# Three of fifteen routed experts split ahead of time and loaded whole; a wait on the query stores moved

## What was changed

- In the self stage GpSimd now also splits the weights of experts 9, 12 and 15, each in three pieces of 128x1024. SyncE loads each raw piece (512 KB), and stores the high and the low piece to a scratch tensor `w_pre`. The loads of the output weights move to the last four-odd groups of that stage, since their buffers are used for the pieces.
- In the expert stage GpSimd only issues two DMAs of 1536 KB each for those three experts, from `w_pre` into the slot. Splits remain for 12 experts. TensorE waits on a second semaphore per tile, whose count it reads from a fourth row of the tile table.
- In the cross stage three blocks of zeros are stored in each middle iteration, where there were two in each but the last; the self stage stores none any more.
- At the start of the cross stage the wait for all stores of the staged queries moves: VectorE takes it behind its first four maxima, ScalarE behind its first four exponentials.

```diff
@@ build_cross, scalar and vector
         for rt in range(RT):
             exps(0, 0, rt)
+        act.wait_ge(stage_out, 32 * (NP + 1))
...
-        dve.wait_ge(stage_out, 32 * (NP + 1))
         for rt in range(RT):
             maxes(0, 0, rt)
+        dve.wait_ge(stage_out, 32 * (NP + 1))
@@ build_self, gpsimd step
+            if g == 3 and has_group(v, last):
+                pre_low(i, 0)
+            if g < 2 and has_before(i, v):
+                pre_low(i - 1, g + 1)
             if ahead(1):
                 norm(u + 1, (v + 1) % 2)
+            if g >= 2 and has_group(v, last):
+                pre_high(i, g - 2)
+            if g == 0 and has_before(i, v):
+                pre_high(i - 1, 2)
@@ build_moe
+WHOLE = tuple(PRE_FIRST + PRE_STEP * m for m in range(NPRE))
+SPLIT = tuple(e for e in range(1, NE) if e not in WHOLE)
...
+        def whole_load(e):
+            pool.wait_ge(whole_in, 32 * WHOLE.index(e) + 16)
+            for part in range(2):
+                pool.dma_start(f32(slot(e)[part]).rearrange("p (s c) -> p s c", s=PIECES),
+                               t["w_pre"][WHOLE.index(e), part].rearrange("s p c -> p s c")).then_inc(whole_in, 16)
...
             pool.sem_inc(slot_free, 1)
-            pool.tensor_copy(slot(e)[0], raw[(e + 1) % 2]).then_inc(pool_hi, 1)
-            pool.wait_ge(pool_hi, e)
-            expert_low(e)
-            if e + 2 < NE:
-                expert_load(e + 2)
+            if e in WHOLE:
+                whole_load(e)
+                continue
+            pool.tensor_copy(slot(e)[0], raw[j % 2]).then_inc(pool_hi, 1)
+            pool.wait_ge(pool_hi, j + 1)
+            expert_low(e, j)
+            if j + 2 < len(SPLIT):
+                expert_load(j + 2)
@@ build_moe, tensor
+            loaded = pe.value_load(tab[0:1, 3 * NTILE + i:3 * NTILE + i + 1], min_val=16, max_val=32 * NPRE + 16)
             off = pe.value_load(tab[0:1, NTILE + i:NTILE + i + 1], min_val=0, max_val=(NSLOT - 1) * SLOT)
             pe.wait_ge(w_ready, ready)
+            pe.wait_ge(whole_in, loaded)
```

More of the change, by code:

```diff
@@ L522 @@
 FIRST = 4
+FILLS = 3
 def build_cross(nc, ctx, sem, t, keep):
@@ L611, in iteration @@
         def iteration(i, first, last):
+            if not (first or last):
+                fill(FILLS * i - FILLS)
             if not last:
-                fill(2 * i)
                 for j in range(2):
@@ L622, in iteration @@
                     sp.dma_start(XT[:], x_d[i]).then_inc(xt_in, 16)
-            if not last:
-                fill(2 * i + 1)
+                if not (first or last):
+                    fill(FILLS * i - FILLS + 1 + j)
         tiles(sp, iteration)
@@ L965 @@
 WO_SPLIT = (2, 3, 4, 5)
-WO_STEPS = (2, 4, 6, 7)
+WO_STEPS = (0, 1, 2, 3)
+PIECES, PIECE = 3, KC * BANK // 2
+PRE_FIRST, PRE_STEP, NPRE = 9, 3, NT // 2 - 1
 def build_self(nc, ctx, sem, t, keep):
@@ L979, in build_self @@
     tab = sb("rope_s_tab", [P, 2, 3, DH // 2])
-    wo_raw = keep["ahead"] + [sb("wo_last", [P, KC, BANK])[:]]
+    wo_raw = [sb("wo_first", [P, KC, BANK])[:]] + keep["ahead"]
+    sets = [a.rearrange("p k x -> p (k x)") for a in keep["ahead"]]
+    p_raw, p_high = ([a[:, j * PIECE:(j + 1) * PIECE] for a in sets] for j in range(2))
+    p_in, p_out = keep["pre_in"], keep["pre_out"]
+    pre_seen, pre_hi, pre_lo = sem("pre_seen"), sem("pre_hi"), sem("pre_lo")
     WO = [Shared(ws, c * WSZ, (KC, D)) for c in range(HQ // 2 // KC)]
@@ L1037, in plan, with has_group, has_before @@
         return GI * i + v, 2 * i + v // HKV, v % HKV, ahead
+    def has_group(v, last):
+        return not last and v >= HKV
+    def has_before(i, v):
+        return v < HKV and not (isinstance(i, int) and i == 0)
     def turns(eng, step):
@@ L1055, in _ @@
         sp.dma_start(raw[4], t["w_qkv"][4]).then_inc(w_in[4], 16)
+        for done in keep["cleared_later"]:
+            sp.sem_clear(done)
         def step(i, v, last):
             u, tt, g, ahead = plan(i, v, last)
[L1058 to L1061, removed]
+            pre_moves(i, v, last)
+            if last and v in WO_STEPS:
+                c = WO_STEPS.index(v)
+                if c:
+                    sp.wait_ge(p_out[c - 1], 32 * NPRE)
                 sp.dma_start(wo_raw[c], t["w_o"][:, c * KC:(c + 1) * KC, :]).then_inc(wo_in[c], 16)
@@ L1076, in step, with pre_moves @@
                 store(u - 1, tt if g else tt - 1, (g - 1) % HKV, (v - 1) % 2)
-            if g == 2 and not last and not isinstance(i, int):
-                r = 2 * NT - 4 + 2 * i + v // HKV
-                sp.dma_start(t["xs_r"][r], t["zeros"]).then_inc(keep["fill_in"], 16)
+        def pre_moves(i, v, last):
+            g = v % HKV
+            if g < PIECES and has_before(i, v):
+                m = i - 1
+                sp.wait_ge(pre_lo, PIECES * m + g + 1)
+                for part, src in enumerate((p_high[g], p_raw[g])):
+                    sp.dma_start(t["w_pre"][m, part, g], src).then_inc(p_out[g], 16)
+            if g >= 1 and has_group(v, last):
+                m = i
+                if isinstance(i, int):
+                    if v == HKV + 1:
+                        sp.wait_ge(w_ready, WCH)
+                else:
+                    sp.wait_ge(p_out[g - 1], 32 * m)
+                sp.dma_start(p_raw[g - 1], t["w_exp"][PRE_STEP * m + PRE_FIRST + 1, :, (g - 1) * PIECE:g * PIECE]).then_inc(
+                    p_in[g - 1], 16)
         def store(u, tt, g, j):
@@ L1131, in step, with pre_high, pre_low @@
                 pool.tensor_copy(AS.hi, a_first).then_inc(wo_hi, 1)
+        def pre_high(m, j):
+            pool.wait_ge(p_in[j], 16 * m + 16)
+            pool.sem_inc(pre_seen, 1)
+            pool.tensor_copy(p_high[j].bitcast(F32R), p_raw[j]).then_inc(pre_hi, 1)
+        def pre_low(m, j):
+            pool.wait_ge(pre_hi, PIECES * m + j + 1)
+            pool.tensor_tensor(p_raw[j].bitcast(F32R), p_raw[j], p_high[j], ALU.subtract).then_inc(pre_lo, 1)
         def wo_high(c):
@@ L1403 @@
 NBLK = NE * NT + DUMMY
-assert NBLK // NT == 2 * NT - 2 + 2 * (NT // 2 - 2)
+assert NBLK // NT == FILLS * (NT - 2)
 XR, YR, HR = 4, 3, 3
@@ L1407 @@
 ON_WAY = 3
+WHOLE = tuple(PRE_FIRST + PRE_STEP * m for m in range(NPRE))
+SPLIT = tuple(e for e in range(1, NE) if e not in WHOLE)
+assert WHOLE[-1] == NE - 1 and PIECES * PIECE == 2 * KC * I + NIT * D
 C_BIAS, C_TRI, C_TRIG, C_DIAG = 0, NE, NE + NE * NE, NE + NE * NE + NG * NG
@@ L1414 @@
 C_REAL = C_STEP + NE
-C_END = C_REAL + NE
+C_WHOLE = C_REAL + NE
+C_END = C_WHOLE + NE
 def _route_rows(bias):
@@ L1423, in _route_rows @@
     step = np.where(np.arange(NE) == NE - 1, 0, np.where(slot == NSLOT - 1, 1 - NSLOT, 1)) * SLOT
-    real = (np.arange(NE) < NE - 1).astype(np.float32)
+    after = np.arange(1, NE + 1)
+    split, loaded = np.isin(after, SPLIT), 32 * np.isin(after, WHOLE)
     parts = [bias, tri.ravel(), tri_g.ravel(), -1e30 * np.eye(GS).ravel(), np.arange(TOPK), np.arange(NE) * T,
-             np.arange(NT) * P - (np.arange(NT) == 0), step, real]
+             np.arange(NT) * P - (np.arange(NT) == 0), step, split, loaded]
     return np.concatenate([np.asarray(p, np.float32) for p in parts]).reshape(1, C_END)
@@ L1469, in build_moe @@
     cw = sb("choice_weight", [P, NT, TOPK])
-    full, cum, tabx = sb("tiles_of", [P, NE]), sb("tiles_to", [P, NE]), sb("table_cols", [P, 4])
+    full, cum, spare = (gate_f[:, j, :] for j in range(3))
+    tabx = sb("table_cols", [P, 4])
     pairs = cmp_e[:].rearrange("p i a j -> p (i a j)")[:, 0:NG * GS * GS].rearrange(
@@ L1477, in build_moe @@
     pos_si = sb("slot_sorted_int", [P, NT, TOPK], mybir.dt.int32)
-    full_c, spare = cmp_e[:].rearrange("p i a j -> p (i a j)")[:, 0:NE * NT].rearrange(
-        "p (i j) -> p i j", j=NT), sb("blocks_spare", [P, NE])
-    tab = sb("table_int", [1, 3 * NTILE], mybir.dt.int32)
+    full_c = cmp_e[:].rearrange("p i a j -> p (i a j)")[:, 0:NE * NT].rearrange("p (i j) -> p i j", j=NT)
+    tab = sb("table_int", [1, 4 * NTILE], mybir.dt.int32)
     cum_i = sb("tiles_to_int", [1, NE], mybir.dt.int32)
@@ L1528, in build_moe @@
     sh_hi, sh_lo, e0_hi, e0_lo = sem("sh_hi"), sem("sh_lo"), sem("e0_hi"), sem("e0_lo")
-    pool_hi, w_ready = sem("pool_hi"), sem("w_ready")
+    pool_hi, w_ready, whole_in = sem("pool_hi"), sem("w_ready"), sem("whole_in")
     a_mm, silu_made, prod_made, hid_hi, hid_lo = (
@@ L1555, in _ @@
         sp.dma_start(ones_p[:], t["ones_p"]).then_inc(con_in, 16)
-        sp.dma_start(col_p[:], t["col_p"]).then_inc(con_in, 16)
         sp.dma_start(raw[0], t["w_exp"][0]).then_inc(raw_in[0], 16)
@@ L1621, in slot, with expert_low, expert_load @@
             return WS[:, at:at + wcol], WS[:, at + wcol:at + 2 * wcol]
[L1623 to L1628, removed]
+        def expert_low(e, j):
+            pool.tensor_tensor(slot(e)[1], raw[j % 2], f32(slot(e)[0]), ALU.subtract).then_inc(w_ready, 1)
+        def expert_load(j):
+            pool.wait_ge(w_ready, j)
```

(58 more changed lines are left out.)

## The computation

```python
x = x + cross_attention(layernorm(x), ctx)      # 16 heads, softmax over 1024
x = x + self_attention(layernorm(x))            # 32 heads, 4 kv heads, causal
h = layernorm(x)                                # 1024 tokens
w, sel = route(h)                               # top 4 of 16 experts, 2 of 4 groups
for e in range(16):                             # g, u: 256x512, d: 512x256
    y = silu(h @ g[e].T) * (h @ u[e].T) @ d[e].T
    acc = acc + cw[:, e, None] * y
x = x + acc + shared_expert(h)
```

## Where the time went without the edit

| what | value |
|---|---|
| median of three executions | 1463.95 us (1459.25 to 1467.0) |
| the profiled execution | 1467.53 us, span 1465.5 us |
| granted TensorE clock, mean | 0.966 |
| PE busy | 1347.0 us (92%) |
| DVE, ACT, POOL busy | 802.9, 728.0, 574.7 us |
| self stage, 820 to 980 us | PE 158.59 of 160 us, ACT 121.05, DVE 74.61, POOL 54.94; DMA share 0.40 |
| 1300 to 1405 us | PE 100.59 of 105 us, POOL 88.83; DMA share 0.61 |
| 1405 to 1466 us | PE 27.72 of 61 us, POOL 35.78; DMA share 0.69 |
| PE's waits for split expert weights, 1170 us on | 4.0 us, 2 times, the longest 2.3 us |
| load of one expert's raw weights (1536 KB) | 7.7 us from issue to landing |

### Its profile

One profiled execution on the slowest core, in us unless ns is written; L12 is line 12 of the kernel. 1 busy time (PEld: TensorE's weight loads), 2 busy tenths in 40 slices (PEclk: granted clock), 3 DMA queues, 4 the chain that ended last, 5 costly groups with the idle time before them and its releaser, 6 DMA issues. The chain is left out here.

```text
span 1465.5 us, 22812 instructions
## 1 busy us (share of the span) xinstructions
PE 1347.0 (92%) x7136; PEld 1104.2 (75%) x7136; DVE 802.9 (55%) x1372; ACT 728.0 (50%) x1736; POOL 574.7 (39%) x351
## 2 busy tenths in 40 slices
PE   5999799999999999999987999997989889999991
PEld 4777577878787878887866888886778768787770
DVE  4444465666666666666654444445399843432245
ACT  2444465565556565655544777777311213333330
POOL 2430323232332324141103333335356486328975
PEclk9998799999999999999998999999899999999996
DMA  5786432231414151513042334432543256545767
GB/s 211 255 270 199 158 130 80 101 122 65 164 50 179 43 186 43 186 43 115 1 175 72 101 109 137 136 108 101 225 158 115 87 205 206 179 129 209 251 197 221
DMA packets 78984, 209.66 MB, mean 143 GB/s; under 512 B 5888, under 2 KB 39168, under 8 KB 72960
## 3 DMA queue, kind: packets, MB, share of 16 engines
q1 hardware_dynamic: 69472, 163.65, 32.5%
q0 software_dynamic: 7136, 38.80, 8.0%
q10 hardware_dynamic: 2304, 6.29, 1.1%
HBM read 154.46 MB, written 92.01 MB: 168 GB/s over the span
## 5 line engine op out<-in xcount | busy, mean ns | idle before, releaser
L787 DVE TENSOR_TENSOR probsT_lo<-psTr,probsT_hi 128x512 fp32r<-128x512 f32 x256 | 176.7, 690 | 166.0 <-ACT probsT_hi L740 165.9
L740 ACT CAST probsT_hi<-psTr 128x512 fp32r<-128x512 f32 x256 | 150.0, 586 | 197.5 <-PE psTr L874 193.7
L874 PE MATMUL psTr<-ident,probs 128*128 128x128 f32 x1024 | 153.6, 274 | 12.0 <-DVE probsT_lo L787 5.9
L874 PEld LDWEIGHTS psTr<-ident,probs 128*128 128x128 f32 x1024 | 124.2, 141 | 51.4 <-DVE probsT_lo L787 14.6
L782 DVE TENSOR_REDUCE nmax<-psS 128x1 f32<-128x1024 f32 x128 | 155.4, 1215 | 13.3 <-DMA qe<-stage 7.0
L652 POOL TENSOR_TENSOR w_slots<-ctx_f,w_slots 128x512 fp32r<-128x512 f32 x32 | 41.3, 1290 | 279.3 <-ACT w_slots L703 279.3
L696 ACT ACTIVATE probs<-psS,nmax 128x1024 f32<-128x1024 f32 x128 | 143.6, 1122 | 14.4 <-DVE nmax L782 14.4
L79 PE MATMUL psS<-w_slots 128*128 128x512 f32 x256 | 113.3, 443 | 6.5 <-ACT probs L696 4.6
L79 PE MATMUL psV<-probsT_hi,w_slots 128*128 128x512 f32 x256 | 114.8, 448 | 0.6
L79 PE MATMUL bank<-w_slots,ao_first_hi 128*128 (+1 forms) x244 | 102.8, 421 | 7.1 <-POOL w_slots L1624 4.0
L1624 POOL TENSOR_TENSOR w_slots<-w_ahead,w_slots 128x3072 fp32r<-128x3072 f32 x15 | 102.5, 6836 | 1.2
(11 more groups left out here) (300 smaller groups left out, 3306.4 us busy)
## 6 DMA issues: line engine op xcount, KB each, us to landing
w_ahead<-w_exp POOLq DMA_DIRECT2D x14, 1536.0 KB, 7.7
qe<-stage SPq DMA_DIRECT2D x16, 1024.0 KB, 6.8
w_slots<-qe SPq DMA_DIRECT2D x15, 1024.0 KB, 4.9
wraw<-w_pairs SPq DMA_DIRECT2D x8, 1792.0 KB, 9.5
early<-xs SPq DMA_DIRECT2D x47, 256.0 KB, 3.0
xs<-h_rows SPq DMA_DIRECT2D x47, 256.0 KB
early<-ctx SPq DMA_DIRECT2D x16, 512.0 KB, 9.5
ao<-attn_out SPq DMA_DIRECT2D x32, 256.0 KB, 3.0
```

The lines of the kernel that those rows point to most:

```text
L740: act.copy(PT[k % PTN].hi[:], psT[slot][:]).then_inc(turned_hi, 1)
L787: dve.tensor_tensor(out, psT[slot][:], f32(hi), ALU.subtract).then_inc(turned_free, 1)
L874: last = pe.transpose(psT[slot][:, q * P:(q + 1) * P], src(q), ident[:])
```

## Timing with the edit

Change in run time: +0.66%.

The changed kernel took 1474.54 us (median of 8, 1470.39 to 1477.59) against 1463.33 us of the kernel before on the same chip. The ratio is 1.0066, 95% interval 1.0049 to 1.0083: about 10 us slower. Its profiled execution has a span of 1472.9 us, 7.4 us above the 1465.5 us of before.

A forecast was written before the change was run, and what follows sets the result against it. The prediction took GpSimd's splits and then its gathers to set the end. Its terms, 14 + 2 + 3 - 1 - 2 = 16 us saved, gave 1448 us, with a range of 1438 to 1460 us.

The forecast's parts named there:

- A further register load at each of 47 tiles: 2 us: Expert stage, TensorE: another register load for each of the 47 tiles may cost 2 us.
- Three splits fewer free GpSimd 29 us earlier, near 1377 us, and bring the end forward by 14 us: Expert stage's end: three splits of 9.6 us leave GpSimd, free near 1377 instead of 1406 us; 14 us saved.
- VectorE's last 16 additions: Kernel's end: from 1435 us, 16 additions behind VectorE's last tile take 13.5 us, so the span closes near 1451.5 us.
- A whole load takes 15 us and is in time: Expert stage: loading 3 MB takes 15 us, and its slot is free earlier than TensorE needs the expert.
- TensorE's 4 us of waits for split weights go: Expert stage: TensorE's 4.0 us of waits for split weights mostly go, moving its last tile forward by 2 us.
- Cross stage: 3 us: Cross stage's start: VectorE idled 6.98 us until the query stores had landed; about 3 us should come back.
- Self stage: 29 us on GpSimd cost 1 us: Self stage: 9 added pieces, 29 us on GpSimd, nearly fit its waits before norms; 1 us allowed since TensorE is full.
- The way named to the other side: Delayed self-stage norms and late 3 MB loads, TensorE waiting 8 us per expert: 1472 us; slower by over 0.5%: 0.05.

## Afterwards

### Why the prediction was wrong

The forecast was 1448 us; measured were 1474.54 us against 1463.33 us of the kernel before, slower where faster was forecast. Point by point, by what each step was:

- **A further register load at each of 47 tiles: 2 us. This step failed, and it is the main cause of the measured outcome.** With one more register read per tile, and nothing else, the kernel before took 1479.14 us in place of 1465.41 us (ratio 1.0093, interval 1.0061 to 1.0125). Gaps of about half a microsecond appeared ahead of the first matmul of nearly every tile, 22.3 us in all, where 2.8 us had been; in the changed kernel they are 24.7 us. The median distance from tile to tile went from 4.87 to 5.48 us, with a wait added too to 5.60 us, and in the changed kernel it is 5.58 us. One further wait alone cost little: 1468.94 us, ratio 1.0025 (1.0005 to 1.0044). The term was short by a factor of about ten: up to the 39th tile the read cost 19.1 us. TensorE was busy in 96% of the tile stage before (100.59 of 105 us), so there was hardly idle time in which the gaps could vanish.
- **Three splits fewer free GpSimd 29 us earlier, near 1377 us, and bring the end forward by 14 us.** The first half did not come: GpSimd was free at 1399.0 us in the changed kernel, 7.2 us earlier than before. It fills five slots and cannot run ahead of TensorE, which frees them; in the old kernel it splits without a pause only from 1333.7 us on. The second half was right in part. With three splits left out of the kernel before, at no cost elsewhere, it took 1455.9 us in place of 1466.33 us. The first gather moved by 7.0 us, from 1407.6 to 1400.6 us, then stood at the other condition, that the tiles of expert 12 have landed. The prediction named landed tiles, but gave them no time and took VectorE's last 16 additions as what binds; those had their data late, as the 32 gathers took 48.9 us from wherever they began. The end came 23.4 us behind the copy of the last tile, where the forecast has 16.6 us. In the changed kernel the slow tiles turned this around: GpSimd waited 17.4 us for the tiles and the first gather came at 1416.4 us, 8.8 us later than before. A part of the 23 us by which the tiles were longer was paid back there: the 12.6 us between expert 12's last tile and the first gather shrank to 4.8 us.
- **A whole load takes 15 us and is in time.** The duration was right in size: 10 to 13 us by the median in the changed kernel, 15.9 us from the first issue to the last landing where it ran next to a raw load. It was in time in the changed kernel, where TensorE waited 1.0 us. With the third read and the second wait taken out and GpSimd counting instead, the tiles were at 4.86 us again and TensorE waited 10.3 us for expert 12; that kernel took 1468.66 us, ratio 1.0025 (1.0002 to 1.0049), so it won nothing. By an estimate from its rows some 7 us of the 10.3 us come from GpSimd's own wait for an earlier load, and some 3 us from the load being longer than the split. Beside the last load a store of tile results took 7.8 us in place of 2.4 us, which held the first gather back by about 4 us. With the loads left out as well it took 1449.69 us (ratio 0.99, interval 0.9868 to 0.9932). So the loads have a price at the fast pace, of which the slow tiles of the changed kernel hid most; its size is not shown apart from how the counting was built.
- **TensorE's 4 us of waits for split weights go.** They went (1.0 us for whole loads), and it did not matter at the new pace.
- **Cross stage: 3 us.** Right in kind; with the first maxima at 152.3 in place of 155.2 us, the self stage began 5.1 us earlier, and 2 to 6 us earlier between any two profiles of the two versions. The moved wait was not tried without the moved stores of zeros.
- **Self stage: 29 us on GpSimd cost 1 us.** Right: 249.2 against 248.3 us from its first exponential to the expert stage's first statistics, which is within what profiles of the same code differ by. A low piece took 2.4 us, a high one 1.0 us. From 820 to 980 us the pieces take 28.6 us of GpSimd, and its idle time before the norms shrank by 18.5 us; for the rest it had other idle time, being busy 54.94 of 160 us before.
- **The way named to the other side** had the norms delayed and whole loads that land late, 8 us for each of three experts. Neither is in the changed kernel; that its 1472 us are near the measured time is luck.

The whole is told by two kernels. The change without its third read and second wait per tile and without its whole loads took 1449.69 us, 16.6 us under the kernel before in the same series. With them its tiles up to the 39th took 24.5 us longer (215.6 against 191.1 us) and its span was 25.3 us longer. The gaps before the tiles, over all 47, are 24.7 against 3.4 us. That the 16.6 us are near the 18 us that the forecast has without its term for the read is luck too: by the profiles, 6.2 us of the difference lie ahead of the first copied tile (forecast: 2 us), 1.2 us in the stretch to the 39th, 8.3 us between that and the first gather, and 2.2 us behind. The time of the first copied tile alone varied by 7.5 us between profiles of kernels with the same stages ahead of it.

Left open: why one more read costs half a microsecond when the two before it leave gaps of only 2.8 us in all. The profile has no line for a register load. It was not tried to place the reads earlier in a tile. Nor is the wait's share sure: the lower end of its interval is 1.0005. Open as well is what the change would give with whole loads, one count and no waiting on GpSimd.

The Trainium skill, page "Perfetto Trace Analysis", section "Tensor Engine Instruction (MATMUL, LD_WEIGHTS)", says that the sequencer decodes an instruction and pushes it before it can take the next, and that the profiler's window starts only at the operand prefetch. This agrees with the traces here in that the cost of one further read per tile shows only as idle time of TensorE with the releaser "issue", 22.3 us in place of 2.8 us; how long one read occupies the sequencer no run here shows.

### What to carry to other kernels

On an engine that is busy 96% of a stage, price every register read in its instruction stream per tile, and test it alone: one unused read in the old kernel gave this answer. Fold what the engine must know into a number that it already reads, and let an idle engine do the counting, but then see that this engine is not itself made to wait: here GpSimd stood 7.05 us in the middle of a split, and every later expert came later. Before work is taken off an engine, list all conditions of what follows it with their times; only the distance to the next condition is won.

### What the runs showed of the hardware

- One TensorE register read per tile, its result unused, added 0.61 us to the median distance of two tiles (4.87 to 5.48 us), and 19.1 us to the 38 distances up to the 39th tile, 0.50 us each.
- Three loads of 1536 KB in flight together, a raw one and the two of a whole expert, took 7.3 us (the raw one) and 13.0 us (the other two, by the median). From 1367 to 1380 us the core moved 399 GB/s. The Trainium skill, page "DMA: Bandwidth & Descriptors", section "Specifications", gives a ceiling of 435 GB/s for the fabric and about 358 GB/s for one core's memory. The 399 GB/s lie under the first and over the second, so the second did not bind here.
- A store of 256 KB that was issued 1.7 us behind the first of the two loads of a whole expert took 7.8 us to land; the median of all such stores in that run was 2.4 us.
- 32 indirect gathers of 256 KB took 47.7 to 50.8 us from the first issue to the end of the last, in eight kernels whose first gather lay between 1392.0 and 1423.9 us.
